# Moving the layer-norm statistics of the last stage to TensorE, ScalarE and GpSimd, and issuing two weight loads earlier

**Profile.** How to read it: one execution, slowest core, us unless ns; L and a number is a source line. 1 busy time by engine, 2 the same in 40 slices (tenths; PEclk the granted TensorE clock), 3 DMA queues, 4 the chain that set the end, 5 groups by cost and what they waited for, 6 DMA issues and landing times.

```text
span 829.1 us, 20173 instructions
## 1 busy us (share of the span) xinstructions
PE 646.1 (78%) x5071; PEld 510.9 (62%) x5072; DVE 586.0 (71%) x2705; ACT 341.2 (41%) x1123; POOL 274.9 (33%) x534
## 2 busy tenths in 40 slices
PE   2299999999999999949999999994775757575432
PEld 1277777777777777737777777773554646454311
DVE  4277777777887778875444444441489999999995
ACT  1133333333333333314444444442255666666563
POOL 4024444444444444450000000001776646563230
PEclk9996666666676656658999999998555555555655
DMA  7500000000000000021111111111110010100000
GB/s 254 213 22 28 27 27 27 27 27 27 27 27 27 27 27 27 24 64 43 51 51 51 51 51 51 51 51 36 38 33 22 26 32 25 35 25 13 8 12 26
DMA packets 40506, 35.40 MB, mean 43 GB/s; under 512 B 6979, under 2 KB 37024, under 8 KB 40096
## 3 DMA queue, kind: packets, MB, share of 16 engines
q1 hardware_dynamic: 35520, 26.32, 10.3%
q0 software_dynamic: 4096, 8.40, 3.4%
q10 hardware_dynamic: 864, 0.39, 0.2%
HBM read 22.96 MB, written 12.06 MB: 42 GB/s over the span
## 4 chain that ended last, share of the span: by engine, by line
PE 44%; DVE 33%; issue 10%; DMA 4%; ACT 3%; POOL 3%; SPq 2%; DVEq 1%; ACTq 0%; POOLq 0%
PE bank L616 10%; PE bank L828 9%; PE bank L838 6%; PE bank L813 3%; PE bank L831 3%; PE bank L626 3%; PE bank L604 2%; DVE g_rh L1189 2%; DVE amax L1536 2%; DVE g_rh_p L1191 2%; DVE xt_sb L1528 2%; POOL we_sb L555 2%; DVE stats L1476 2%; PE bank L633 2%; ACT g_r L967 2%
## 5 line engine op out<-in xcount | busy, mean ns | idle before, releaser
L555 POOL DMA_INDIRECT we_sb<-slots_out,slot x64 | 65.4, 1022 | 226.2 <-DMA slots_out<-e_y 204.5
L828 PE MATMUL bank<-we_sb,xg_t 128*128 x450 | 99.6, 332 | 0.0
L626 PE MATMUL bank<-ws_sb,h 128*128 128x128 f32 x256 | 90.8, 456 | 0.0
L909 PE MATMUL bank<-r_t,rwh_sb 128*128 128x32 f32 x254 | 74.2, 385 | 15.0 <-ACT r_t L1101 13.8
L909 PEld LDWEIGHTS bank<-r_t,rwh_sb 128*128 128x128 f32 x254 | 64.1, 311 | 28.6 <-ACT r_t L1101 26.6
L1029 ACT ACTIVATE e_at<-bank 128x384 f32<-128x384 f32 x75 | 36.8, 490 | 103.9 <-PE bank L813 103.9
L616 PE MATMUL bank<-g_rh_p,w_prod 128*128 128x32 f16 x384 | 50.8, 198 | 35.6 <-DVE g_rh L1189 19.6
L616 PEld LDWEIGHTS bank<-g_rh_p,w_prod 128*128 128x128 f16 x384 | 35.3, 112 | 66.8 <-ACT g_z L969 22.2
L537 POOL DMA_INDIRECT slots_in<-h_tok,sent x64 | 65.8, 1028 | 25.9 <-issue 25.4
L971 ACT ACTIVATE g_c<-bank 128x32 f32<-128x32 f32 x128 | 25.2, 197 | 106.0 <-PE bank L616 106.0
L1364 DVE TENSOR_TENSOR xg_t<-bank,xg_t 128x128 f16<-128x128 f32 x75 | 21.8, 291 | 63.6 <-ACT xg_t L1021 63.6
(11 more groups left out here) (220 smaller groups left out, 1850.5 us busy)
## 6 DMA issues: line engine op xcount, KB each, us to landing
xg<-slots_in SPq DMA_DIRECT2D x75, 64.0 KB, 1.7
slots_out<-e_y SPq DMA_DIRECT2D x75, 64.0 KB, 1.6
e_gl<-in_we SPq DMA_DIRECT2D x32, 144.0 KB, 2.1
we_sb<-in_we SPq DMA_DIRECT2D x1, 2304.0 KB, 16.6
res<-in_x_tok SPq DMA_DIRECT2D x1, 2048.0 KB, 11.5
out<-o_sb SPq DMA_DIRECT2D x32, 64.0 KB, 1.5
xt_sb<-in_x_t SPq DMA_DIRECT2D x1, 1792.0 KB, 7.1
slots_in<-h_tok,sent POOLq DMA_INDIRECT x64, 2.3
```

Of the source, the lines that this page charges most:

```text
L555: pool.indirect_dma_start(out=y_got[:, k, 2 * m + p, :], out_offset=None, in_=slots_out, in_offset=bass.IndirectOffsetOnAxis(ap=slot[:, k, ...
L626: return pe.matmul(a_ps[:, at], h2[p][:, :, :], ws1_sb[:, at], start=(part == 0), stop=False, skip_group_check=True)
L828: pe.matmul(ps[p][:, 0:HR], xg_t[p][:, x_part, :], we1_p[:, ds(e * (2 * HR) + (at + w_part * W_LO), HR)], start=(x_part == 0 and w_part == ...
L909: pe.matmul(rx_ps[p][:, s * BATCH:(s + 1) * BATCH], rwh_sb[:, :], prev, start=False, stop=False, skip_group_check=True).then_inc(r_done, 1)
```

**Old kernel.**

| what | value |
|---|---|
| time, median of 3 runs | 831.32 us (830.96 to 832.08) |
| the profiled execution: its time, its span | 831.7 us, 829.1 us |
| busy over the span: PE, PEld, DVE, ACT, POOL | 646.1, 510.9, 586.0, 341.2, 274.9 us |
| 40 to 330 us (GRU): PE, DVE, ACT busy | 269.69, 229.38, 97.93 of 290 us |
| 700 to 740 us (layer 1): PE, DVE, ACT, POOL busy | 25.73, 38.84, 25.79, 23.23 of 40 us |
| granted TensorE clock, 40 to 330 and 700 to 740 us | 0.68 and 0.50 of full speed |

**Computes.**

```python
x = x + ffn0(gru(x, cond_1024, ...))              # ffn0: shared GEGLU + top 2 of 12 experts
x = x + bitnet_ffn(rnn(x, cond_1024, Wx, Wh, b), ...)

def rnn(x, h0, Wx, Wh, b):                        # 128 steps, one after the other
    next_h = jnp.tanh(prev_h @ Wh + (x_t @ Wx + b))

def layernorm(x, w, b):
    mu = jnp.mean(x, axis=-1, keepdims=True)
    var = jnp.mean(jnp.square(x - mu), axis=-1, keepdims=True)
    return (x - mu) * jax.lax.rsqrt(var + EPS) * w + b

def act_quant_fake(x):
    scale = 127.0 / jnp.clip(jnp.max(jnp.abs(x), axis=-1, keepdims=True), EPS, None)
    return jnp.clip(jnp.round(x * scale), -128.0, 127.0) / scale

def bitnet_ffn(x, ...):                           # 128 -> 512 -> 128, ternary weights
    h = layernorm(x, ln1_w, ln1_b)                # over 128
    h = bitlinear(h, w1, b1)                      # act_quant_fake(h) @ quantized w1 + b1
    h = jax.nn.gelu(h, approximate=False)
    h = layernorm(h, ln2_w, ln2_b)                # over 512
    return bitlinear(h, w2, b2)
```

**Change tried.** In layer 1 the transpose of the RNN's output becomes a product with a 128x256 matrix: the first half centres (identity minus 1/128), the second centres and applies ln1's weight. ScalarE squares the centred half and the gelu's output with a running sum, and its gelu sums too; GpSimd turns the sums into means and the variances into inverse roots with one power operation. VectorE scales and biases the first product in one operation (it was ScalarE and GpSimd). The rounding goes through fp16 with the offset taken off behind the transposes, the bias of the RNN and b2 enter through bias products (the latter one more small product per quad in the first stage), and the residual is kept by a transfer instead of an addition on GpSimd. The first two chunks of the experts' weights are issued ahead of the large inputs.

```diff
+            load_weights(0)
+            load_weights(1)
             sp.dma_start(xt_sb[:, first:TOKENS], x_t[:, first:TOKENS]).then_inc(gru_x, 16)
...
-            for c in range(QUADS):
-                if c >= 2:
-                    sp.wait_ge(w1_lo, c - 1)
-                sp.dma_start(w_stage[c % 2][:, 0:W_CHUNK], we1[:, c * W_CHUNK:(c + 1) * W_CHUNK])\
-                  .then_inc(w1_in[c % 2], 16)
+            for c in range(2, QUADS):
+                sp.wait_ge(w1_lo, c - 1)
+                load_weights(c)
...
+            def keep(m):
+                sp.wait_ge(x1_ready, 2 * m + 2)
+                sp.dma_start(res[:, ds(2 * m, 2), :], x1[:, :, :]).then_inc(x1_kept, 16)
...
                 if 2 <= m < PAIRS - 3:
                     collect(m + 3, 0)
-                if m + 1 < PAIRS:
-                    pool.wait_ge(x1_ready, 2 * (m + 2))
-                    pool.tensor_tensor(res[:, 2 * (m + 1):2 * (m + 2), :], x1[:, :, :],
-                                       b2_sb[:, :].unsqueeze(1).to_broadcast([P, 2, D]), ALU.add).then_inc(x1_kept, 1)
+                if m >= 1:
+                    if valid(m - 1, 0, PAIRS):
+                        pool.wait_ge(sq1_ready, 2 * m)
+                    if valid(m - 3, 0, PAIRS):
+                        pool.wait_ge(sq2_ready, 2 * m - 4)
+                    pool.tensor_scalar(var_e[:, :], ssq[:, :], EPS, None, ALU.add).then_inc(var_ready, 1)
+                    pool.wait_ge(var_ready, m)
+                    if m >= 2:
+                        pool.wait_ge(to_int_ready, m - 1)
+                    pool.tensor_tensor(rsq[:, :], var_e[:, :], minus_half[:, :], ALU.pow).then_inc(rsq_ready, 1)
...
-                        pool.tensor_tensor(hid[:, p, :], hid[:, p, :], b1_sb[:, :], ALU.add).then_inc(hid_ready, 1)
...
-                    pool.tensor_scalar(q1[:, :, :], qm1[:, :, :], -MAGIC, 1.0, ALU.add, ALU.mult).then_inc(q1_ready, 1)
+                if 0 <= m - 2 < PAIRS:
+                    pool.wait_ge(gel_ready, 2 * m - 2)
...
+                    pool.tensor_tensor(means[:, :, :], sums[:, :].unsqueeze(2).to_broadcast([P, 2, 2]),
+                                       mean_w[:, :, :], ALU.mult).then_inc(mean_ready, 1)
...
             def down_bias():
...
+                add(y_ps[:, 0:D], ones_b[:, :], bias3[:, BX_AT:BX_AT + D])
...
             def rnn_x(p):
...
+                add(rx_ps[p][:, 0:P], bias3[:, RB_AT:RB_AT + P], ones_b[:, :])
...
             def turn_r(p):
-                pe.transpose(rt_ps[:, p * P:(p + 1) * P], r_t[p][:, :, :], ident[:, :]).then_inc(rT_done, 1)
+                pe.matmul(rt_ps[:, 2 * p * P:2 * (p + 1) * P], r_t[p][:, :, :], turn_w[:, :, :], start=True, stop=True)\
+                  .then_inc(rT_done, 1)
...
-                        if at in ((0, 0), (0, 1)) and valid(m - 5, 0, PAIRS):
-                            pe.wait_ge(q2_ready, 2 * m - 9 + s)
-                            turn_q2(m - 5, s)
+                        if at == (0, 1) and valid(m - 5, 0, PAIRS):
...
+                            down(0)
+                            down(1)
...
+                        if at == (1, 0) and valid(m - 4, 0, PAIRS):
+                            for i in range(2):
+                                pe.wait_ge(q2_ready, 2 * m - 7 + i)
...
+                                turn_q2(m - 4, i)
...
-                            down(0)
-                            down(1)
...
             def copy_x1(m):
...
-                               ACT.Copy).then_inc(x1_t_ready, 1)
+                               ACT.Identity, bias=b2_off[:, :]).then_inc(x1_t_ready, 1)
...
-            def integers2(m, p):
...
-                act.activation(q2[:, p, :], ln2[:, p, :], ACT.Copy, bias=-MAGIC).then_inc(q2_ready, 1)
-            def scale_m1(m, p):
...
-                act.activation(hid[:, p, :], m1_ps[p][:, :], ACT.Copy, scale=dq[:, p:p + 1]).then_inc(m1_scaled, 1)
+                act.activation(q2[:, p, :], ln2[:, p, :], ACT.Copy, bias=MAGIC_H,
+                               scale=to_int[:, 2 + p:3 + p]).then_inc(q2_ready, 1)
...
-                act.activation(gel[:, p, :], hid[:, p, :], ACT.Gelu).then_inc(gel_ready, 1)
+                act.activation(gel[:, p, :], hid[:, p, :], ACT.Gelu, accum_out=sums[:, p:p + 1]).then_inc(gel_ready, 1)
+            def square1(m, p):
...
+                act.activation(sq_out[:, 0:D], rt_ps[:, 2 * p * P:(2 * p + 1) * P], ACT.Square, scale=1.0 / math.sqrt(D),
+                               accum_out=ssq[:, p:p + 1]).then_inc(sq1_ready, 1)
+            def square2(m, p):
...
+                act.activation(sq_wide[:, :], gel[:, p, :], ACT.Square, scale=1.0 / math.sqrt(HID),
+                               bias=means[:, p, 1:2], accum_out=ssq[:, 2 + p:3 + p]).then_inc(sq2_ready, 1)
...
                         if at in ((0, 0), (0, 1)) and valid(m - 3, 0, PAIRS):
-                            gelu(m - 3, s)
-                        if at == (0, 3) and valid(m - 2, 0, PAIRS):
+                            square2(m - 3, s)
+                        if at in ((0, 0), (0, 1)) and valid(m - 1, 0, PAIRS):
+                            square1(m - 1, s)
+                        if at == (0, 2) and valid(m - 2, 0, PAIRS):
                             round1(m - 2, 0)
                             round1(m - 2, 1)
+                        if at == (0, 2) and valid(m - 4, 0, PAIRS):
+                            round2(m - 4, 0)
...
-                        if at in ((1, 0), (1, 1)) and valid(m - 5, 0, PAIRS):
-                            copy_q2(m - 5, s)
+                        if at in ((1, 0), (1, 1)) and valid(m - 4, 0, PAIRS):
+                            copy_q2(m - 4, s)
...
+                        if at in ((1, 2), (1, 3)) and valid(m - 2, 0, PAIRS):
+                            gelu(m - 2, s - 2)
...
+                def hidden(p):
+                    if has_2:
+                        dve.wait_ge(m1_done, 2 * m - 3 + p)
+                        dve.scalar_tensor_tensor(hid[:, p, :], m1_ps[p][:, :], dq[:, p:p + 1], b1_sb[:, :], ALU.mult,
+                                                 ALU.add).then_inc(hid_ready, 1)
+                def scaled1(p):
+                    return dve.scalar_tensor_tensor(ln1[:, p, :], rt_ps[:, (2 * p + 1) * P:2 * (p + 1) * P], rsq[:, p:p + 1],
+                                                    ln1b_sb[:, :], ALU.mult, ALU.add)
...
-                        n = sig(dve.bn_stats(stats[:, p, :], rt_ps[:, p * P:(p + 1) * P]))
...
-                        n = sig(dve.bn_stats(stats[:, 2 + p, :], gel[:, p, :]))
...
-                            n = sig(dve.bn_aggr(mv[:, i, :], stats[:, i, :]))
...
-                    n = sig(dve.tensor_tensor(rsq_t[:, 0, :], guess[:, :], guess[:, :], ALU.mult))
...
-                    n = sig(dve.scalar_tensor_tensor(rsq[:, :], rsq_t[:, 4, :], 0.5625, better[:, :], ALU.add, ALU.mult))
...
                     summed(0)
...
+                    ins = summed(1)
...
+                    if has_3:
+                        dve.wait_ge(mean_ready, m - 2)
+                        n = sig(centred2(0))
...
                     combined(0)
...
                     combined(1)
...
+                    if has_3:
+                        centred2(1)
+                    dve.wait_ge(rsq_ready, m)
+                    if has_1:
...
+                        sig(scaled1(0))
+                        scaled1(1).then_inc(ln1_done, 1)
...
                             n = sig(dve.scalar_tensor_tensor(ln2[:, p, :], n2[:, p, :], rsq[:, 2 + p:3 + p],
                                                              ln2b_sb[:, :], ALU.mult, ALU.add))
+                    hidden(0)
...
                         n_max = sig(dve.tensor_reduce(amax[:, 0:2], ln1[:, :, :], AX_X, ALU.max,
                                                       apply_absolute_value=True))
+                    hidden(1)
```

More of the change, by code:

```diff
@@ L13 @@
+import math
 from contextlib import ExitStack
@@ L38 @@
 MAGIC = 12582912.0
+MAGIC_H = 1536.0
 N_SLOT_TILES = 2 * TOKENS // P + E - 1
@@ L52 @@
 BIAS_ROWS = N_BIAS // P
+BX_AT, RB_AT = N_BIAS, N_BIAS + P
+ROWS = BIAS_ROWS + 2
 W_SCALE = 64.0
@@ L104, in build @@
         wr_sb = sb("wr_sb", [P, E])
[L105 to L108, removed]
+        bias_in = sb("bias_in", [ROWS, P])
+        bias_r = sb("bias_r", [ROWS, 2, P])
+        bias_p = sb("bias_p", [ROWS, 3, P], BF16)
+        bias3 = sb("bias3", [P, ROWS * P], BF16)
         wx_sb = sb("wx_sb", [P, P])
         rwh_sb = sb("rwh_sb", [P, P])
-        rb_sb = sb("rb_sb", [P, 1])
         w1_raw = sb("w1_raw", [P, HID])
@@ L123, in build @@
         ln2b_sb = sb("ln2b_sb", [P, HID])
-        b2_sb = sb("b2_sb", [P, D])
+        b2_col = sb("b2_col", [P, 1])
+        b2_off = sb("b2_off", [P, 1])
         xt_sb = sb("xt_sb", [P, TOKENS])
@@ L218, in build @@
         touched = sb("touched", [P, 2])
-        stats = sb("stats", [P, 4, 6])
-        mv = sb("mv", [P, 4, 2])
+        turn_w = sb("turn_w", [P, 2, P])
```

(146 more changed lines are left out.)

173 lines of the change are left out of this document (69 added, 104 removed).

**Estimate beforehand.** The prediction took ScalarE's initial weight wait and VectorE in layer 1 as deciding, with ScalarE, TensorE and RNN steps setting the turn afterwards: 831.3 - 14.5 - 24 - 6 + 3, about 790 us, 8 times in 10 between 773 and 806.

**After the run.** The kernel now needs 9.1% less time.

The changed kernel takes 756.02 us (median; 755.47 to 756.91) beside 831.70 us of the kernel before on the same chip: ratio 0.9086, 95% interval 0.9075 to 0.9097, 75.7 us less. The forecast was 790 us with a range of 773 to 806.

A forecast was written before the change was run, and what follows sets the result against it.

The forecast's parts named there:

- The start: First quad: ScalarE's wait for the first weight chunk nearly all goes once it is issued ahead of large inputs, -14.5 us.
- The bias products: GRU stage, TensorE 93% busy: 32 more bias products cost +3 us.
- the turn of layer 1: Layer 1 pair: 13.6 us falls to 11.8, set by ScalarE, TensorE and the RNN's steps; -24 us over 13 full pairs.
- larger transposes: Layer 1, TensorE: the doubled transposes cost 2 x 0.44 us more.
- a new round trip: Layer 1: sum, mean, square, power and scaling run over three engines in fixed order; no separate size given.
- The filling and draining turns: Layer 1: the five turns in which the pipeline drains give some 6 us more.
- The way to a slower time: Layer 1 round trip through ScalarE and GpSimd makes turns 15.5 us, GRU stage slows 20 us: 834 us; slower 0.02.

**Why the prediction was wrong.**

The direction was right and the size was not: 41 us were forecast, 75.7 were measured, 756.02 us against a range that ended at 773.

**The start was right.** The forecast was 14.5 us from issuing the first weight chunks ahead of the large inputs. With this alone the old kernel took 817.80 us instead of 830.78, so 13.0; of ScalarE's wait of 14.59 us nothing was left in the changed kernel.

**The bias products were mis-sized.** 3 us were set against the gain for 32 more small products in the GRU stage. The stage took 308.8 us before and 308.9 after: 0.1 us, although TensorE was 93% busy there. Between 40 and 330 us TensorE was busy 269.7 us before and 276.3 after (at a granted clock of 0.68 and 0.62), so the added work went into time in which it had stood idle.

**The step that failed is the turn of layer 1, put at 11.8 us per pair; it measured 9.34.** It took ScalarE's wait of 2.7 us for VectorE off the old turn of 13.6, which gives 11.0, and said that the change then only adds to it, 0.8 us by larger transposes and a new round trip.

With the work of the old arrangement, 11.0 was near: with VectorE relieved in two places (GpSimd's b1 addition cut from 512 columns to 4, and most of the statistics left out), the turn was 10.80 us. The second half failed. Both costs are real: the transposes of the RNN's output took TensorE 1.96 us of each turn where they had taken 0.87, and VectorE waits 0.6 us per turn for the inverse roots. But the change also takes away two hand-overs, and the forecast set nothing down for them. The first quantized tile went from ScalarE through GpSimd to TensorE, which still stood 2.0 us of each 10.80 us turn for it with the RNN's next step behind. The second tile went over ScalarE a second time, 0.63 us for each of its halves, and VectorE waited 0.8 us for that. With these passes gone as well (and the rounding with them), and the old order of the work kept, the turn was 10.04 us and the program took 773.58 us; TensorE's wait was then 0.9 us.

A sign of it was in the trace before: TensorE stood 4.2 us per turn, not 2.7, and 13.55 - 4.2 is 9.35, the turn that was measured. The forecast read the wait of the engine in the middle of the chain and not that of the one at its end. That the subtraction comes out so exactly is partly luck, as TensorE's own work changed too, and as VectorE relieved less than in the change could not have kept up: it was busy 9.8 us per turn in the kernel that took 773.58 us and 8.5 in the changed one. The forecast had put that last figure at 9.6.

**The main cause of the outcome**, then: the change takes work off VectorE and hand-overs out of the chain of each turn of layer 1. Layer 1 gained 61.4 us. VectorE's relief alone, put into the old kernel by the two edits named above, gave 40.1 us (790.70 us beside 830.78), and the removed passes about 18 us more (773.58 us, 58.2 less than the old kernel beside it). Another 13 us, outside layer 1, are the earlier weight loads. Within VectorE's relief, GpSimd's b1 addition alone is worth 29.9 us, since it stretched VectorE's operations: one over 4 columns lasted 822 ns beside it and 149 ns without. The statistics alone are worth 24.1 us; together they give less than their sum of 54.0.

**What stays open** are 75.7 - 13.0 - 58.2 = 4.5 us of the program and 0.7 us of the turn (10.04 against 9.34). The nearest candidate is VectorE itself, which was 97% busy in the nearest kernel with 9.8 us of work per turn and has 8.5 in the changed one; part of that is the b2 addition, which left GpSimd and beside which the centring still lasted 978 ns instead of 746. The others are the first product, which VectorE now scales and biases itself instead of ScalarE and GpSimd in turn, the new order of the gelu and the second tile's transposes, and TensorE's higher clock. They were not run apart. The shorter tanh is the weakest of them: with it put back to 284 ns the changed kernel took 756.35 us.

**The filling and draining turns.** 13 full turns were given 24 us and the five in which the pipeline drains 6 us, at 1.8 us per full turn; a full turn gained 4.2. From the first scales of layer 1 to the last, the two traces gained 63.3 us, of which 42.1 in the ten full turns, 8.6 in the three before and 12.7 in the four after them. That is 2.9 and 3.2 us per turn, less than a full turn gained and more than was forecast, probably for the same reason. Against this the way from the RNN's first product to the first scales grew from 15.5 to 18.4 us.

**The way to a slower time** was added up wrongly, though nothing hung on it. A turn of 15.5 us in place of 13.6 adds 30 us over 16 pairs, and with 20 us for the GRU stage and the 14.5 us of the start that makes 831.3 + 30 + 20 - 14.5, about 867 us, and not 834. The turn fell, so this case never came up.

**What to carry to other kernels.**

When a loop over several engines is bound by one, the floor under it is not the turn less the wait of any one engine that is handy. In this case the wait to read was that of the engine with a long dependent chain in program order behind it (TensorE with the RNN, 4.2 us). Then count which hand-overs in that wait the change removes besides the work, and check that no engine's own work per turn is longer than what is left: in the kernel nearest to the change VectorE's own work of 9.8 us all but filled the turn of 10.04. If tiny operations on VectorE last several times as long as the same operation elsewhere in the trace, look at what GpSimd does at that moment; narrowing that one GpSimd operation is a quick way to price it. Work taken off beside a GpSimd operation that stays can come back as stretching of what is left: with the statistics thinned alone, the centring rose from 1089 to 1580 ns. Reliefs of the same chain do not add: 29.9 and 24.1 us alone made 40.1 together.

**What the runs showed of the hardware.**

- TensorE's granted clock stood at 0.50 (1.2 GHz) from 590 to 740 us of the kernel before and at 0.66 between 640 and 680 us after the change, a mix of its two levels (1.2 and 2.4 GHz), with TensorE busy 90% instead of 66%. The RNN's product fell from a mean of 377 to 333 ns. The groups by line before (640 to 790 us) and after (600 to 700 us):

```profile
L909 PE MATMUL bank<-r_t,rwh_sb 128*128 128x32 f32 x168 | 47.7, 377 | 8.4 <-ACT r_t L1101 7.9
...
L945 PE MATMUL bank<-r_t,rwh_sb 128*128 128x32 f32 x172 | 41.9, 333 | 8.1 <-ACT r_t L1158 7.6
```

- A running sum on ScalarE costs an instruction of its own, about 0.19 us, behind each activation. Groups by line of the changed kernel, 600 to 700 us:

```profile
L1136 ACT ACTIVATION_READ_ACCUMULATOR sq_out<-bank 128x1 f32 x22 | 4.3, 197 | 0.0
L1146 ACT ACTIVATION_READ_ACCUMULATOR sq_wide<-xt_sb,means 128x1 f32 x22 | 4.2, 190 | 0.0
...
L1125 ACT ACTIVATION_READ_ACCUMULATOR xt_sb<-xt_sb 128x1 f32 x21 | 4.0, 189 | 0.0
```

- A power over 4 columns takes 1164 ns on GpSimd, and an addition over as many 470 ns in the same kernel and stretch:

```profile
L605 POOL TENSOR_TENSOR rsq<-var_e,minus_half 128x4 f32<-128x4 f32 x11 | 12.8, 1164 | 0.9
...
L601 POOL TENSOR_SCALAR var_e<-ssq 128x4 f32<-128x4 f32 x11 | 5.2, 470 | 4.0 <-ACT sq_out L1136 3.6
```
